# Replacing short loops over strips by bodies of one whole image pair

**Profile.** How to read it: one execution, slowest core, us unless ns; L and a number is a source line. 1 busy time by engine, 2 the same in 40 slices (tenths; PEclk the granted TensorE clock), 3 DMA queues, 4 the chain that set the end, 5 groups by cost and what they waited for, 6 DMA issues and landing times. The chain is left out here.

```text
span 4836.6 us, 224558 instructions
## 1 busy us (share of the span) xinstructions
PE 4342.4 (90%) x98530; PEld 2602.7 (54%) x98530; DVE 3108.9 (64%) x12792; ACT 2741.4 (57%) x4580; POOL 1580.4 (33%) x1335
## 2 busy tenths in 40 slices
PE   0899999999999999989999999999999999457998
PEld 0555555555555555555555555555555555226766
DVE  0576776777767676767676767777777777226433
ACT  4566666666666566656566656656566555102444
POOL 2333333333333333434333333333333434000000
PEclk9999999999999999999999999999999999666999
DMA  8222222222222222222222222211111111673999
GB/s 282 98 92 90 92 92 82 85 91 92 92 90 92 73 92 92 92 78 94 83 92 90 94 90 76 89 58 58 58 58 58 58 55 50 204 268 99 340 340 336
DMA packets 286095, 549.54 MB, mean 114 GB/s; under 512 B 14864, under 2 KB 229296, under 8 KB 270448
## 3 DMA queue, kind: packets, MB, share of 16 engines
q1 hardware_dynamic: 198608, 480.00, 28.3%
q10 hardware_dynamic: 84768, 55.06, 4.6%
q0 software_dynamic: 1792, 0.52, 0.2%
HBM read 358.30 MB, written 176.16 MB: 111 GB/s over the span
## 5 line engine op out<-in xcount | busy, mean ns | idle before, releaser
L504 POOL TENSOR_TENSOR rstd<-vare,minus_half 128x16 f32<-128x16 f32 x256 | 742.3, 2900 | 2145.0 <-DVE vare L703 2145.0
L778 PE MATMUL bank<-xt,conv_w 64*32 64x512 f32 (+1 forms) x18432 | 1112.5, 594 | 4.3 <-issue 3.2
L712 DVE SCALAR_TENSOR_TENSOR act_h<-bank,rstd,ffn_b 128x64 f32<-128x64 f32 x4096 | 797.5, 274 | 7.3 <-PE bank L778 5.8
L721 DVE SCALAR_TENSOR_TENSOR x<-bank,x_b,xt 128x512 f32<-128x512 f32 x512 | 350.7, 744 | 659.5 <-PE bank L778 659.5
L571 ACT ACTIVATE hid<-bank,conv_b 128x512 f32<-128x512 f32 x256 | 161.9, 684 | 919.5 <-PE bank L778 919.5
L690 DVE BATCH_NORM_STATS2 stats<-x1t 128x6 f32<-128x64 f32 x4096 | 543.9, 211 | 185.1 <-ACT x1t L584 106.3
L508 POOL TENSOR_TENSOR prob<-prob,rden 128x512 f32<-128x512 f32 x512 | 517.9, 1043 | 316.3 <-DVE rden L683 316.3
L778 PEld LDWEIGHTS bank<-xt,conv_w 64*32 64x32 f32 x18432 | 380.6, 105 | 414.5 <-issue 375.7
L778 PE MATMUL bank<-xw,g_w 128*128 128x512 f32 x1024 | 550.3, 641 | 22.9 <-POOL xw L512 17.5
L667 DVE TENSOR_REDUCE mx<-bank 128x8 f32<-128x512 f32 x512 | 329.6, 685 | 267.6 <-PE bank L778 267.4
L778 PE MATMUL bank<-x1t,colb 128*64 128x512 f32 x1024 | 470.8, 603 | 6.7 <-ACT act_h L589 6.7
(11 more groups left out here) (142 smaller groups left out, 6205.8 us busy)
## 6 DMA issues: line engine op xcount, KB each, us to landing
xt<-in_x SPq DMA_DIRECT2D x240, 640.0 KB, 5.0
out<-stage SPq DMA_DIRECT2D x256, 512.0 KB, 8.0
xg<-in_x SPq DMA_DIRECT2D x96, 1024.0 KB, 8.3
mode_columns<-zs ACTq DMA_DIRECT2D x256, 160.0 KB
work<-mode_columns SPq DMA_DIRECT2D x40, 1024.0 KB, 10.8
xs<-in_x SPq DMA_DIRECT2D x8, 4096.0 KB, 20.2
w<-in_w ACTq DMA_DIRECT2D x2, 6400.0 KB, 54.3
xt<-in_x SPq DMA_DIRECT2D x8, 1152.0 KB, 5.5
```

The lines of the kernel that those rows point to most:

```text
L504: pool.tensor_tensor(rstd[:, q], vare[:, q], minus_half[:], ALU.pow).then_inc(rstd_ok[q], 1)
L712: last = v.scalar_tensor_tensor(out=act_h[:, q, h, a * C:a * C + C], in0=bank[B_F[q][a]][:, h * C:h * C + C], scalar=rstd[:, q, h, a:a + 1 ...
L721: last = v.scalar_tensor_tensor(out=x1[:, :, at], in0=bank[B_A[q][k]][:].rearrange("c (h w) -> c h w", h=WS), scalar=x1_b[:], in1=xt[par][ ...
L778: return p.matmul(o, l, r, start=start, stop=stop, skip_group_check=True)
```

**Timings so far.**

| | us |
|---|---|
| median of 3 runs | 4834.49 (4827.79 to 4836.44) |
| profiled execution, its own time | 4838.45 |
| span of the profiled execution | 4836.6 |
| TensorE (PE) busy | 4342.4 (90% of the span) |
| VectorE (DVE) busy | 3108.9 (64%) |
| ScalarE (ACT) busy | 2741.4 (57%) |
| GpSimd (POOL) busy | 1580.4 (33%) |

**Computes.**

```python
qk = conv1x1(x, qk_w, qk_b); q, k = split(qk); v = conv1x1(x, v_w, v_b)
attn = softmax(einsum('ntc,nsc->nts', windows(q), windows(k)) * SCALE)   # windows of 8 x 8 pixels
attn_out = conv1x1(from_windows(attn @ windows(v)), out_w, out_b)
gate = sigmoid(relu(x.mean(axis=(2, 3)) @ se1_w.T + se1_b) @ se2_w.T + se2_b)
ms = conv1x1(relu(conv3x3(x, ms1_w) + ms1_b), ms2_w, ms2_b)
x1 = x + attn_out * gate + ms
out = x1 + fc2(gelu(fc1(layernorm_over_channels(x1))))
# second layer: Hartley transform, mixing of the lowest 20 x 20 modes with w1,
# inverse transform, Gaussian blur over all four axes, a mask over columns
```

**Change tried.** The loops over 6 and 8 strips become plain Python loops over all 32 strips of a pair, which the program holds one after the other. The first and the last pair have no loop left and constant strip numbers. The loop over the two middle pairs stays, with a body of 32 strips and one gate. The loops with which SyncE issues the loads are not changed.

```diff
-        SHORT, LONG = 6, 8
...
             turn(0, 0)
-            strip(1, 0, 0, 1, since=0)
-            strip(2, 1, 1, 1, since=1)
-            with e.Fori(0, (STRIPS - 2) // SHORT) as i:
-                for j in range(SHORT):
-                    s = e.snap(i * SHORT + (2 + j))
-                    strip(e.snap(s + 1), j % 2, s, 1)
+            for s in range(STRIPS):
+                strip(s + 1, s % 2, s, 1, since=min(s, 2))
             turn(1, STRIPS)
             with e.Fori(0, PAIRS - 2) as k:
                 first = e.snap(k * STRIPS + (STRIPS + 1))
-                with e.Fori(0, STRIPS // LONG) as i:
-                    for j in range(LONG):
-                        s = e.snap(i * LONG + j)
-                        strip(e.snap(first + s), j % 2, s, e.snap(k + 2))
+                for s in range(STRIPS):
+                    strip(e.snap(first + s), s % 2, s, e.snap(k + 2))
                 turn(e.snap(k + 2), e.snap(first + (STRIPS - 1)))
-            with e.Fori(0, (STRIPS - 2) // SHORT) as i:
-                for j in range(SHORT):
-                    s = e.snap(i * SHORT + j)
-                    strip(e.snap(s + (ALL - STRIPS + 1)), j % 2, s, None)
-            strip(ALL - 1, 0, STRIPS - 2, None)
-            strip(ALL, 1, STRIPS - 1, None, until=1)
+            for s in range(STRIPS):
+                strip(ALL - STRIPS + s + 1, s % 2, s, None, until=min(2, STRIPS - s))
             drain(ALL + 1)
```

**Estimate beforehand.** TensorE was taken to bound the stage. Removing fourteen jumps was to save 6 x 9.4 + 8 x 2.8 = 78 us from 4834.5 us, about 4756 us; the prediction was 4757 us, range 4738 to 4785 us.

**Outcome.** The kernel now needs 1.8% less time.

The changed kernel takes 4745.91 us (median of 4 runs, 4743.36 to 4748.18) beside 4834.19 us for the kernel before (4 runs): 88 us less, a ratio of 0.9819 with a 95% interval of 0.9802 to 0.9836. The span of its profiled execution is 4746.0 us.

A forecast was written before the change was run, and what follows sets the result against it.

The forecast's parts named there:

- A jump of the middle pairs costs 9.4 us: Middle pairs' eight-strip loop: each of six removed jumps costs TensorE about 9.4 us, with gaps of 2.80 and 3.96 us.
- A jump of the first and last pair costs 2.8 us: Short loops of first and last pair: each of eight removed jumps costs TensorE 2.8 us, its longest unexplained wait.
- Short waits in straight code: First pair, code without any jump: some 23 short TensorE waits, about 18 us in 32 strips, would stay.
- Half clock behind the gaps: After a middle-pair jump: the cost beyond the gaps fits the granted clock, mean falling from 1.00 to 0.83 over 30 us.
- The way to the slower side: Straight code of 32 strips: one more 0.8 us stall in each of 128 strips costs 102 us; slower had chance 0.04.

**Why the prediction was right, and which terms were too small.**

**The main cause** is the one that was forecast: TensorE, which sets the end of this stage, stood still after each jump of a loop, mostly with a lower clock behind it, and 14 such jumps are gone. With six of them put back, in the middle pairs alone, the kernel took 4804.2 us and 63 of the 88 us were lost again, by the ratios to the kernel before. With the counts in registers again but no jump put back it took 4738.8 us, the same as the changed kernel within the intervals, so less register work is not the cause. That what TensorE waited for is its instructions is shown for the second of the two gaps at a jump (below); for the first it fits and was not separated.

**The forecast of 4757 us** was 11 us above the measured 4745.9 us; the direction and the mechanism held, but both prices of a jump were short, and where one pair came out right, two errors met.

- *A jump of the middle pairs costs 9.4 us*, read from one jump. Its gaps, 2.80 and 3.96 us, were the smallest of the six removed: all six have 44.0 us of gaps, 7.3 us a jump. The strip it was compared with, 10.14 us from the first product to the convolution, was not undisturbed either, as the median strip takes 9.73 us. Against that the six cost 10.05 us each, 60 us together, where 56 us was forecast. The middle pairs fell by 69.7 us in the traces. Short waits in straight code, which the forecast had left in place, fell there from 23.9 to 17.1 us (the gaps of 1.3 us and more left out). That the change did this isn't shown: with all six jumps in place and the loop moved by 64 instructions, they were some 9 us.
- *A jump of the first and last pair costs 2.8 us.* This took the longest gap and put at nothing, without a reason, the lower clock that came behind most of these jumps. The gaps themselves were of that size (2.56 to 3.02 us at all eight), but the strips behind these jumps took 12.6 to 14.6 us from the start of the gap to the convolution, where the median strip takes 9.73 us: 4.6 us a jump in the first pair and 4.1 us in the last, about 35 us for the eight, where 22 us was forecast. In the first pair there was a second gap as well, of 1.59 and 1.34 us at two of the four jumps; the pair fell by 15.9 us where 11 us was forecast. The last pair fell by 10.2 us, near its 11 us, but by luck: its short waits grew from 4.7 to 9.6 us and hid what the jumps had cost beyond 2.8 us.
- *Half clock behind the gaps* was forecast as part of the middle jumps and held: TensorE was busy for 19.4 us less over the same 46612 products of the middle pairs, and after the jump that is left four projections took 3.78 us where they otherwise take 1.98 us.
- *The way to the slower side*, straight code that stalls more often than a loop, came only in the last pair, with those 4.9 us. With no loop at all the kernel took 4732.0 us, and waits of TensorE without a visible cause fell from 122.4 us in 96 to 50.6 us in 71 with the change.

The pairs of the two traces fell by 95.8 us and the medians by 88.3 us; 5.8 us of the difference lies in the last stage, which the change doesn't touch and whose length varied by 4.9 us between the five other kernels run.

**Why a middle jump cost more than twice as much as one of the last pair** was open at the prediction. TensorE's instructions come in packets of 16.4 KB (12.75 MB in 778); 12.75 MB for 197060 products and weight loads gives an estimate of some 64 bytes each and so 256 to a packet. After a jump of a short loop TensorE waited for 1.8 to 3.5 us. Wherever it stood still a second time, that gap ended 7.4 to 8.6 us after the jump, in every kernel. In the middle loop before, the second gap came after 33 products and was 4 to 5 us long; with the six jumps put back, which gives the loop another place in the program, it came after 3 products. Moving that loop by 64 instructions, with every jump kept, moved it to 97 products, where at most 2.4 us of it was left, and took the kernel from 4804.2 to 4771.9 us. Moving it by 256 brought the gaps back after 3 products (4844.6 us, 40.7 us of them for the 256 added instructions). So the second gap is the wait for the block of 256 instructions that follows the jump's target, and its size depends on how far into its own block the target lies. That the loop of the last pair lay early enough in a block fits its single gaps, but was not tested. The Trainium skill, "Runtime: NRT & Kernel Launch", section "Instruction fetch mechanics", says that instructions are fetched in order in blocks of 256 and that a taken branch to a block not held stops the engine until the block has come; the packets of 16.4 KB here agree, and the gaps right after the jumps fit it.

**What to carry to other kernels.**

Where the engine that sets the end runs a loop whose body holds thousands of its instructions (here 6 or 8 strips of some 1460 products and weight loads each), look in its timeline just after each jump: one or two gaps with "issue" as their cause point to instruction fetches, and writing the body out takes them away. Here such a loop did not read fewer instructions, as the packets of the instruction queue show (778 with the loops, 756 without the short ones). If the loop must stay, fewer turns help, or a start that lies early in a block of 256 instructions; moving the loop by 64 instructions took away about half of the price of six jumps. Price a jump by how much longer the strip behind it takes than the median strip, and not by its gap alone, and read all jumps before pricing one.

**What was not expected of the hardware.**

- After a jump of a short loop TensorE waited for 1.8 to 3.5 us, and the second gap ended 7.4 to 8.6 us after the jump. At the jump of the outer loop, which follows the gate, the first gap was 4.6 to 5.2 us; part of it may be the wait for the new pair's value weights, which took 1.3 us at the start of the second pair, without a jump, in the kernel with the middle pairs put back.
- Gaps of 7 to 8 us in two parts were followed by a mean clock of 0.83 to 0.89 over 30 us. With the second gap moved away, five jumps had 0.94, with first gaps of 1.98 to 3.46 us, and one with gaps of 2.23 and, 97 products later, 2.37 us had 1.00.
- 64 semaphore increments in a row on TensorE came with a wait of 11.4 us and 256 with one of 40.7 us, by the difference about 0.15 us each.
- Straight code isn't free of such waits: with no loop in the main stage TensorE still waited for 44.2 us, in 65 pieces.
